# A perceptron stage with its second layer's products and turns in another order, one bias product, and a residual sum moved to Pool

**Profile.** The page is one execution under the profiler, slowest core; times in us unless marked ns, Lnnn a source line. Parts: engine busy times, 40 slices in busy tenths (PEclk is TensorE's granted clock), DMA queues, the critical chain, the costliest instruction groups (busy, mean ns, idle before and its releaser), DMA issues. The chain is left out here.

```text
span 2970.8 us, 53510 instructions
## 1 busy us (share of the span) xinstructions
PE 2721.8 (92%) x20496; PEld 1998.9 (67%) x20496; DVE 1830.0 (62%) x3098; ACT 1305.4 (44%) x2497; POOL 1521.2 (51%) x1420
## 2 busy tenths in 40 slices
PE   7999699999983899969999999999986989799999
PEld 6888577777762677745665666666545767678777
DVE  5443477777755756437777777777738887453453
ACT  1122266666653334316666666666642333122222
POOL 0000388888874444308888888888873443000000
PEclk9999799999995999979999999999987989899999
DMA  6553444444437898622323222232314330412210
GB/s 240 215 214 143 116 131 127 123 130 131 128 84 184 205 218 233 209 95 72 87 73 86 74 80 80 73 87 73 85 48 130 100 96 36 156 36 100 100 36 36
DMA packets 215197, 346.98 MB, mean 117 GB/s; under 512 B 37760, under 2 KB 122368, under 8 KB 214944
## 3 DMA queue, kind: packets, MB, share of 16 engines
q1 hardware_dynamic: 214944, 343.56, 39.2%
HBM read 215.48 MB, written 126.89 MB: 115 GB/s over the span
## 5 line engine op out<-in xcount | busy, mean ns | idle before, releaser
L788 DVE TENSOR_REDUCE cross_shift<-cross_mx 128x1 f32<-128x1024 f32 x512 | 590.2, 1210 | 129.3 <-PE cross_mx L578 129.3
L718 ACT ACTIVATE cross_weights<-cross_et 128x512 f32<-128x512 f32 x1024 | 536.9, 600 | 215.9 <-PE cross_et L604 209.2
L757 POOL TENSOR_TENSOR cross_chain<-cross_chain,cross_weights 128x1024 f32<-128x1024 f32 x192 | 456.5, 2409 | 0.0
L784 DVE CUSTOM_DVE_ANT_0 self_mx<-self_mx,self_tri 128x128 f32<-128x128 f32 (+7 forms) x512 | 372.2, 781 | 62.8 <-PE self_mx L578 55.8
L578 PE MATMUL cross_mx<-cross_k_stack,cross_q_stack 97*128 97x512 f32 x1024 | 366.5, 440 | 21.4 <-DMA cross_k_stack<-len_mask 19.4
L757 POOL TENSOR_TENSOR cross_chain<-cross_weights 128x1024 f32<-128x1024 f32 x128 | 312.4, 2441 | 134.8 <-ACT cross_weights L718 134.8
L718 ACT ACTIVATE self_weights<-self_et 128x512 f32<-128x512 f32 x576 | 296.2, 607 | 176.6 <-PE self_et L604 176.3
L604 PE MATMUL cross_et<-cross_q_stack,cross_k_stack 99*128 99x512 f32 x1024 | 332.4, 405 | 0.9 <-ACT cross_weights L718 0.6
L747 POOL TENSOR_TENSOR self_pair<-self_weights 128x896 f32<-128x896 f32 (+3 forms) x256 | 329.2, 1307 | 0.0
L578 PEld LDWEIGHTS cross_mx<-cross_k_stack,cross_q_stack 97*128 97x128 f32 x1024 | 167.0, 193 | 130.3 <-DVE cross_shift L788 67.3
L621 PE MATMUL cross_acc<-cross_weights,cross_v 128*32 128x256 f32 x4096 | 250.7, 386 | 0.0
(11 more groups left out here) (242 smaller groups left out, 4847.1 us busy)
## 6 DMA issues: line engine op xcount, KB each, us to landing
self_k_stack<-k_split SPq DMA_DIRECT2D x192, 128.0 KB
self_q_stack<-q_split SPq DMA_DIRECT2D x192, 128.0 KB
cross_k_stack<-k_split SPq DMA_DIRECT2D x192, 128.0 KB
cross_q_stack<-q_split SPq DMA_DIRECT2D x192, 128.0 KB
proj_raw<-in_xt SPq DMA_DIRECT2D x16, 1024.0 KB, 8.3
v_heads<-proj_v_batch SPq DMA_DIRECT2D x8, 2048.0 KB, 8.7
q_split<-proj_stage0hi SPq DMA_DIRECT2D x16, 512.0 KB, 3.6
q_split<-proj_stage0lo SPq DMA_DIRECT2D x16, 512.0 KB, 5.2
```

What stands on the lines that cost most here:

```text
L718: act.activation(pt[n % 2][buffer][:, at:at + width], scored(n, k)[:, 0:width], ACT.Exp, scale=SCALE)\
L757: pool.tensor_tensor(chain[n % 2][c][:, :], so_far[:, :], pt[n % 2][i][:, :], ALU.add).then_inc(sum_done, 1)
L784: dve.tensor_tensor_reduce(out=scores(n, j, 0, end), in0=scores(n, j, 0, end), in1=tri_sb[:, S - end:S], scale=-1.0, scalar=3e38, op0=ALU.add,
L788: dve.tensor_reduce(out, scores(n, j, 0, S), AX.X, ALU.max, negate=True).then_inc(mx_read, 1)
```

**Timings so far.**

- time, median of 3 runs: 2981.85 us (2979.92 to 2982.62)
- the profiled execution's own time: 2972.53 us
- its span: 2970.8 us
- granted TensorE clock, mean of the span: 0.948 of full speed
- whole span, busy: PE 92%, DVE 62%, ACT 44%, POOL 51%
- `mlp`, 2273 to 2340 us, busy us of 67: PE 61.11, DVE 58.14, ACT 25.01, POOL 30.51; clock 0.92
- 2340 to 2400, of 60: PE 53.78, DVE 50.87, ACT 21.37, POOL 27.64; clock 0.89
- 2400 to 2460, of 60: PE 53.47, DVE 51.41, ACT 21.92, POOL 26.45; clock 0.89
- 2460 to 2525, of 65: PE 58.64, DVE 47.86, ACT 22.35, POOL 24.95; clock 0.95
- first `up` product of the first unit starts: 2259.19 us
- first `down` product starts, first and third unit: 2273.50 us, 2339.97 us
- last `down` product starts: 2521.54 us

**Reference program.**

```python
mask0 = 1.0 - jnp.all(x == 0, axis=2, keepdims=True)
z = _mha(x, x, Wq1, Wk1, Wv1, mask0, causal=True)
x1 = _layernorm(x + z, ln1_g, ln1_b)
mask1 = 1.0 - jnp.all(x1 == 0, axis=2, keepdims=True)
z = _mha(x1, context, Wq2, Wk2, Wv2, mask1, causal=False)   # out = (score @ V) * mask1
x2 = _layernorm(x1 + z, ln2_g, ln2_b)
z = jnp.maximum(x2 @ fc1_w.T + fc1_b, 0.0) * mask0
z = (z @ fc2_w.T + fc2_b) * mask0
x3 = _layernorm(x2 + z, ln3_g, ln3_b)
# then, with H_real = x3 and H_fake = ctx_1024:
out = x3 + softmax(x3 @ ctx_1024.T) @ ctx_1024
```

**Change tried.** In the second layer the bias is added with one product of two rows (ones times the high and low parts of the bias) instead of two products with the unit matrix; the low part is moved to the second row by a DMA within the core's memory. TensorE makes the high products of tiles 0 and 1, then their low products, then the high products of tile 2, and so on, with the turns of the next unit between them. The mask `keep1` is multiplied into the reciprocals once, ahead of the loop. The first residual sum is split: VectorE still scales (`scale2`), with four buffers `zn` instead of two, and Pool adds the residual (`sum2`). The lists of VectorE, ScalarE and Pool are reordered to suit.

```diff
@@ -1426,9 +1426,10 @@
         w_hi = [s.sb(f"w_hi{i}", [P, ND, D], F32R) for i in range(2)]
         w_lo = [s.sb(f"w_lo{i}", [P, ND, D], F32R) for i in range(2)]
         b1_sb = s.sb("b1", [P, ND])
-        b2_sb = s.sb("b2", [P, D])
-        b2_part = [s.sb(f"b2{t}", [P, D], F32R) for t in ("hi", "lo")]
-        ident_r = s.sb("ident_r", [P, P], F32R)
+        b2_sb = s.sb("b2", [1, D])
+        b2_lo = s.sb("b2_lo", [1, D], F32R)
+        b2_rows = s.sb("b2_rows", [2, D], F32R)
+        ones_r = s.sb("ones_r", [2, P], F32R)
         half = s.sb("half", [P, 1])
         x1 = [s.sb(f"x1{i}", [P, D]) for i in range(R)]
         z = [s.sb(f"z{i}", [P, ND, P]) for i in range(R)]
@@ -1447,12 +1448,12 @@
         z_rows = [s.bank(f"z_rows{i}") for i in range(2)]
         den_sb = s.sb("den", [B * H, S])
         rden = s.sb("rden", [P, NC, B * H])
-        zn = [s.sb(f"zn{i}", [P, D]) for i in range(2)]
+        zn = [s.sb(f"zn{i}", [P, D]) for i in range(R)]
 
         consts_in, w_in, w_split_hi, w_split = (s.sem(n) for n in ("consts_in", "w_in", "w_split_hi", "w_split"))
         norm_in = [s.sem(f"norm_in{k}") for k in range(2)]
         ready = s.sem("ready")
-        b2_hi, b2_split = s.sem("b2_hi"), s.sem("b2_split")
+        b2_hi, b2_split, b2_in = s.sem("b2_hi"), s.sem("b2_split"), s.sem("b2_in")
         xz_in = [s.sem(f"xz_in{i}") for i in range(R)]
 
         y_done, stats_done, mv_done, ve_done, rstd_done, centred, xn_done, norm_done = (
@@ -1462,7 +1463,7 @@
         up_done, hid_done, hid_lo = s.sem("up_done"), s.sem("hid_done"), s.sem("hid_lo")
         down_done = s.sem("down_done")
         passed = s.sem("passed")
-        z_turned = s.sem("z_turned")
+        z_turned, kept = s.sem("z_turned"), s.sem("kept")
         den_in, den_turned, rden_done, zn_done = (s.sem(n) for n in ("den_in", "den_turned", "rden_done", "zn_done"))
         out = [s.sem(f"out{i}") for i in range(R)]
 
@@ -1479,9 +1480,6 @@
 
         def number(b, h, t):
             return NC * b + R * h + t
-
-
-        TURNS = ((0, 1), (2,), (3,), ())
 
         block = s.block()
 
@@ -1522,11 +1520,13 @@
             sp.dma_start(w_raw[:, :, :], w1.rearrange("(t p) n -> p t n", p=P)).then_inc(w_in, 16)
             load_norm(1)
             sp.dma_start(b1_sb[:, :], b1).then_inc(consts_in, 16)
-            sp.dma_start(b2_sb[:, :], b2.partition_broadcast(P)).then_inc(consts_in, 16)
+            sp.dma_start(b2_sb[:, :], b2.unsqueeze(0)).then_inc(consts_in, 16)
             sp.wait_ge(w_split, 1)
             sp.dma_start(w_raw[:, :, :], w2.rearrange("(t p) n -> p t n", p=P)).then_inc(w_in, 16)
             for t in range(R):
                 load(0, 1, t)
+            sp.wait_ge(b2_split, 1)
+            sp.dma_start(f32(b2_rows[1:2, :]), f32(b2_lo[:, :])).then_inc(b2_in, 16)
             batches(sp, batch)
             store(B - 1, 1, R - 1)
             for i in range(R):
@@ -1537,18 +1537,19 @@
             def reciprocals():
                 dve.wait_ge(den_turned, 1)
                 dve.reciprocal(rden[:, :, :], up[0][:, :].rearrange("p (c h) -> p c h", c=NC)).then_inc(rden_done, 1)
-
-            def sum2(b, h, t):
+                dve.wait_ge(rden_done, 1)
+                for b in range(B):
+                    heads = rden[:, :, b * H:(b + 1) * H]
+                    dve.tensor_tensor(heads, heads, keep1[:, NC * b:NC * (b + 1), :].broadcast_to([P, NC, H]), ALU.mult)\
+                       .then_inc(kept, 1)
+
+            def scale2(b, h, t):
                 n = number(b, h, t)
-                dve.wait_ge(xz_in[t], 32 * (2 * b + h + 1))
                 dve.wait_ge(z_turned, n + 1)
-                dve.tensor_tensor(zn[t % 2][:, :].rearrange("p (h k) -> p h k", h=H), z_rows[t % 2][:, :].rearrange("p (h k) -> p h k", h=H),
+                wait(dve, y_done[0], n - R + 1)
+                dve.tensor_tensor(zn[t][:, :].rearrange("p (h k) -> p h k", h=H), z_rows[t % 2][:, :].rearrange("p (h k) -> p h k", h=H),
                                   rden[:, R * h + t, b * H:(b + 1) * H].unsqueeze(2).broadcast_to([P, H, DK]), ALU.mult)\
                    .then_inc(zn_done, 1)
-                dve.wait_ge(zn_done, n + 1)
-                wait(dve, norm_done[0], n - R + 1)
-                dve.scalar_tensor_tensor(y[0][t][:, :], zn[t % 2][:, :], keep1[:, n, :],
-                                         x1[t][:, :], ALU.mult, ALU.add).then_inc(y_done[0], 1)
 
             def sum3(b, h, t):
                 n = number(b, h, t)
@@ -1592,30 +1593,45 @@
                     nxt = unit_after(b, h)
                     for f in range(ND):
                         if nxt:
-                            sum2(*nxt, f)
+                            scale2(*nxt, f)
                         hidden_lo(b, h, f)
-                        if nxt:
-                            stats_of(0, *nxt, f)
                         if f == 0 and unit_before(b, h):
                             centre(1, *unit_before(b, h), R - 1)
                         if nxt:
                             if f:
                                 centre(0, *nxt, f - 1)
+                        if nxt and f < R - 1:
+                            stats_of(0, *nxt, f)
                             moments(0, *nxt, f)
-                    for t in range(R):
-                        if nxt and t:
-                            for t2 in TURNS[t - 1]:
-                                turned_lo(*nxt, t2)
-                        sum3(b, h, t)
-                        if t:
-                            centre(1, b, h, t - 1)
-                        elif nxt:
-                            centre(0, *nxt, R - 1)
-                        stats_of(1, b, h, t)
-                        moments(1, b, h, t)
+                    sum3(b, h, 0)
+                    if nxt:
+                        stats_of(0, *nxt, R - 1)
+                        moments(0, *nxt, R - 1)
+                        centre(0, *nxt, R - 1)
+                    sum3(b, h, 1)
+                    stats_of(1, b, h, 0)
+                    moments(1, b, h, 0)
+                    stats_of(1, b, h, 1)
+                    moments(1, b, h, 1)
+                    if nxt:
+                        turned_lo(*nxt, 0)
+                        turned_lo(*nxt, 1)
+                    centre(1, b, h, 0)
+                    sum3(b, h, 2)
+                    if nxt:
+                        turned_lo(*nxt, 2)
+                    stats_of(1, b, h, 2)
+                    moments(1, b, h, 2)
+                    if nxt:
+                        turned_lo(*nxt, 3)
+                    centre(1, b, h, 1)
+                    sum3(b, h, 3)
+                    stats_of(1, b, h, 3)
+                    moments(1, b, h, 3)
+                    centre(1, b, h, 2)
 
             dve.memset(half[:, :], -0.5).then_inc(ready, 1)
-            dve.tensor_copy(ident_r[:, :], ident[:, :]).then_inc(ready, 1)
+            dve.memset(f32(ones_r[:, :]), 1.0).then_inc(ready, 1)
             def split_w(i):
                 dve.wait_ge(w_in, 16 * (i + 1))
                 dve.tensor_copy(w_hi[i][:, :, :], w_raw[:, :, :]).then_inc(w_split_hi, 1)
@@ -1625,10 +1641,13 @@
 
             dve.wait_ge(norm_in[0], 32)
             reciprocals()
-            dve.wait_ge(rden_done, 1)
+            dve.wait_ge(kept, B)
+            for t in range(2):
+                scale2(0, 0, t)
             for t in range(R):
-                sum2(0, 0, t)
                 stats_of(0, 0, 0, t)
+                if t + 2 < R:
+                    scale2(0, 0, t + 2)
                 moments(0, 0, 0, t)
                 centre(0, 0, 0, t)
             split_w(0)
@@ -1637,9 +1656,9 @@
             dve.wait_ge(norm_in[1], 32)
             dve.wait_ge(consts_in, 32)
             split_w(1)
-            dve.tensor_copy(b2_part[0][:, :], b2_sb[:, :]).then_inc(b2_hi, 1)
+            dve.tensor_copy(b2_rows[0:1, :], b2_sb[:, :]).then_inc(b2_hi, 1)
             dve.wait_ge(b2_hi, 1)
-            dve.tensor_tensor(b2_part[1][:, :], b2_sb[:, :], f32(b2_part[0][:, :]), ALU.subtract).then_inc(b2_split, 1)
+            dve.tensor_tensor(b2_lo[:, :], b2_sb[:, :], f32(b2_rows[0:1, :]), ALU.subtract).then_inc(b2_split, 1)
             batches(dve, batch)
             centre(1, B - 1, 1, R - 1)
 
@@ -1648,6 +1667,13 @@
             def rstd(k, b, h, t):
                 pool.wait_ge(ve_done[k], number(b, h, t) + 1)
                 pool.tensor_tensor(rs[k][t][:, 1:2], rs[k][t][:, 0:1], half[:, :], ALU.pow).then_inc(rstd_done[k], 1)
+
+            def sum2(b, h, t):
+                n = number(b, h, t)
+                pool.wait_ge(xz_in[t], 32 * (2 * b + h + 1))
+                pool.wait_ge(zn_done, n + 1)
+                wait(pool, norm_done[0], n - R + 1)
+                pool.tensor_tensor(y[0][t][:, :], zn[t][:, :], x1[t][:, :], ALU.add).then_inc(y_done[0], 1)
 
             def add_shift(k, b, h, t):
                 n = number(b, h, t)
@@ -1664,6 +1690,11 @@
```

(81 more changed lines are left out.)

**Outcome.** The edit saved 0.65% of the run time.

| | before | after |
|---|---|---|
| time, median | 2980.89 us (2979.17 to 2982.62, 4 runs) | 2961.53 us (2957.25 to 2965.49, 4 runs) |
| the profiled execution's own time | 2972.53 us | 2957.25 us |
| its span | 2970.8 us | 2955.5 us |
| granted TensorE clock, mean of the span | 0.948 | 0.953 |
| first `mlp` instruction on TensorE | 2224.24 us | 2227.23 us |

The ratio of the times is 0.9935 (95% interval 0.9916 to 0.9953): 19 us faster. In the two profiles the stage from its first `up` to its last `down` product shrinks from 262.35 to 242.38 us, by 20.0 us, and its prologue (first row to first `up`) grows from 34.95 to 36.87 us. The stage also begins 3.0 us later, behind code that the change does not touch, so the two spans differ by 15.3 us.

The account below looks back on a forecast made before the run. TensorE was taken to set the stage's pace, slowed by waits and the clock behind them. Gains of 7 + 12 + 9 + 10 less 9 gave 29 us, from 2981.85 to about 2953 us, range 2940 to 2969.

Parts of the forecast that it names:

- The bias (7 us): Second layer, TensorE's path: 32 bias products of 0.23 us go away, a gain of 7 us.
- the wait for low rows (12 us): Second layer: high products of two tiles ahead of the low ones cover nearly all 13.1 us of waits; gain 12 us.
- the waits for rows to be turned (9 us): TensorE's turns of the next unit's normalized rows come after more products, covering most of the remaining 9 us of waits.
- the clock (10 us): TensorE's slow clock behind its waits costs up to 22 us; 10 us taken as gained when the waits go.
- the new wait that was set against the gains (8 us): Third turn needs a low part now behind five VectorE operations: about 1 us per unit, 8 us lost.
- what sets the pace: TensorE sets the stage's pace, not at its peak: 33.2 us per half batch, 4.4 us of it missing through waits and clock.
- The relief of VectorE: VectorE loses 39.0 us of residual sums; Pool, busy under half the stage, takes 32 sums, some 45 us.
- the forecast's strongest way to the other side: Pool's sums collide with VectorE's centring; turns wait over 2 us per unit at low clock: about 2990 us; slower 0.03.
- The prologue was to lose 1 us: In the prologue of the stage, the change was to cost 1 us, set against the gains.
- The forecast's 0.15 us for a turn: Each of TensorE's 32 turns per half batch was taken as about 0.15 us at the full rate.
- its unit at the full rate: TensorE's half batch: 104 products 0.23 us apart and 32 turns would need 28.8 us, against 33.2 us.

**Why the prediction was right in the time, and where its terms were wrong.**

**The outcome.** The time fell from 2980.89 to 2961.53 us, ratio 0.9935, inside the forecast range of 2940 to 2969 us and about two thirds of the 29 us that the sum gave. The main cause is that TensorE's longest wait in a unit, for low hidden rows, fell from 2.0 to 1.1 us and that the half-rate stretch behind it went with it (granted clock 0.90 before, 1.00 after), so that a unit fell from 34.0 to 31.24 us. The whole gain takes both parts of the change. With TensorE's new order, the lists that were fitted to it and the two-row bias, but the residual sum on VectorE, the stage from first to last product was 253.4 us against 262.4 before; with the sum on Pool as well it was 242.4 us. With the sum on Pool alone, in TensorE's order of before, it was 283.7 us. So the move to Pool pays 11 us behind the new order, and costs 21 us without it. TensorE's new order with the old lists of the other engines was not run.

That the time came near the forecast is in part luck, since the terms were off both ways. The bias (7 us) gave nothing, the wait for low rows (12 us) gave 6.5 us and the waits for rows to be turned (9 us) gave 2.4 us; the clock (10 us) may have given up to 17 us, and the new wait that was set against the gains (8 us) did not come. In the mechanism the forecast had wrong what sets the pace: it was to be TensorE's own work, and after the change it is the hand-over between VectorE and Pool.

**The clock: right in kind, its size open.** The forecast took 10 us back from the slow clock. In a unit of before, some nine products and eight turns ran at half rate, 2.5 us of TensorE's time by their pitches; over seven units that is some 17 us. As a price this is an upper bound: three of these products and four of the turns, some 1.0 us, lie ahead of a 1.04 us wait for Pool, which would have been longer without them. No run held the clock and changed the waits. The same kernel with the sum on VectorE had units of both kinds, 34.05 us with a 2.4 us wait and a clock of 0.90, 31.02 us with 1.2 us and 0.94: of these 3.0 us the clock accounts for half (0.10 x 34.05 less 0.06 x 31.02 is 1.5 us) and the wait itself for 1.2 us.

In the changed kernel a slow stretch cost no time. One middle unit has a clock of 0.95; its window, and all that TensorE waited for in it:

```profile
...
2326.03:2357.32 31.29, 30.19 (x136) 22.61 (x134) 26.66 (x49) 12.70 (x20) 23.04 (x21) 0.95 0.33 102
...
```

```profile
...
PE mlp_down L1822 <- DVE mlp_hidlo L1588: 1.1, 1, 1.1
...
```

TensorE is busy 1.35 us longer than in the unit at full clock, the 1.3 us wait for Pool's rows is gone, and the unit takes 31.29 instead of 31.24 us. Nor does the length of the wait by itself tell whether the clock falls: with the bias over 128 rows, waits of 1.6 us left every middle unit at 1.00, and with the sum on VectorE the units with waits of 1.2 to 1.3 us had 0.94 and 0.95. What decides it stays open.

**The wait for low rows: 12 us forecast, 6.5 us measured.** The step that failed here is that more products ahead of the low ones cover the old wait. The wait fell from 13.1 to 6.6 us in all, since VectorE makes these low parts late again, held up by Pool: with Pool's sums cut to half their columns this wait was gone. Before, too, Pool had a hand in it: the last residual sum ahead of the low part that TensorE waited for took 1.76 us, beside 0.75 us for the one before it, while Pool added a shift.

```profile
...
2342.45 1.27 POOL L1660 TENSOR_TENSOR mlp_x<-mlp_y,mlp_shift 128x512 f32<-128x512 f32 x1
2342.51 1.76 DVE L1550 SCALAR_TENSOR_TENSOR mlp_y<-mlp_zn,all_keep,mlp_x 128x512 f32<-128x512 f32 x1
...
```

**The relief of VectorE: mostly lost.** The forecast let 39.0 us of sums leave VectorE and gave Pool room. Here are one unit's groups on VectorE (busy in all, mean of one in ns, idle time before them and what ended it), first before, then after:

```profile
...
L1574 DVE SCALAR_TENSOR_TENSOR mlp_y<-mlp_y,mlp_mv,mlp_gain 128x512 f32<-128x512 f32 x8 | 7.3, 908 | 0.0
...
L1550 DVE SCALAR_TENSOR_TENSOR mlp_y<-mlp_zn,all_keep,mlp_x 128x512 f32<-128x512 f32 x4 | 5.0, 1258 | 0.1
...
```

```profile
...
L1575 DVE SCALAR_TENSOR_TENSOR mlp_y<-mlp_y,mlp_mv,mlp_gain 128x512 f32<-128x512 f32 x8 | 9.4, 1176 | 0.0
L1563 DVE BATCH_NORM_STATS2 mlp_stats<-mlp_y 128x6 f32<-128x512 f32 x8 | 5.5, 688 | 3.0 <-POOL mlp_y L1676 3.0
...
```

The sums, 5.0 us, are gone, but the eight centrings take 9.4 instead of 7.3 us, and the statistics wait 3.0 us for Pool's sums. VectorE is busy 2.8 us less per unit, and waits 3.0 us for Pool. That Pool's sums would collide with the centring was the forecast's strongest way to the other side; they do, but the turns then wait 1.3 us per unit and not over 2. The collisions are seen in the timeline of after, a Pool sum and a centring that starts under it, and a centring by itself:

```profile
...
2371.25 1.61 POOL L1676 TENSOR_TENSOR mlp_y<-mlp_zn,mlp_x 128x512 f32<-128x512 f32 x1
...
2371.63 1.78 DVE L1575 SCALAR_TENSOR_TENSOR mlp_y<-mlp_y,mlp_mv,mlp_gain 128x512 f32<-128x512 f32 x1
...
2379.52 0.74 DVE L1575 SCALAR_TENSOR_TENSOR mlp_y<-mlp_y,mlp_mv,mlp_gain 128x512 f32<-128x512 f32 x1
...
```

The centring takes 1.78 us where it starts 0.38 us into a Pool sum, and 0.74 us at its shortest in this unit. The Trainium skill, SBUF — State Buffer, section "Who interferes with whom", says that a VectorE instruction with two inputs in that memory contends with a Pool instruction that reads it; this trace agrees, with 1.78 against 0.74 us.

**What sets the unit now.** The forecast sized a unit from TensorE's work. With Pool's sums cut to half their columns, TensorE's work untouched, the unit fell from 31.24 to 29.04 us, and there TensorE, busy 28.58 us of it, set the unit. The four sums in it shrank from 6.4 to 4.2 us and VectorE's busy time by 1.1 us (this group of the changed kernel had the 6.4 us):

```profile
...
L1676 POOL TENSOR_TENSOR mlp_y<-mlp_zn,mlp_x 128x512 f32<-128x512 f32 x4 | 6.4, 1599 | 1.4 <-issue 1.3
...
```

With TensorE's busy time cut by 1.1 us instead, by a bias product over 128 rows, the unit fell by only 0.1 us. VectorE and Pool hand the next unit's rows to each other (scale, sum, statistics, centre, shift), and that chain, not TensorE, is the unit's length, which is why the rest of the forecast gain did not come.

**The bias: 7 us forecast, none gained.** The forecast counted one product of 0.23 us in place of two. The product over two rows costs more: put alone into the kernel before, it made the last unit 0.4 us longer for four tiles, and made over 128 rows in the changed kernel it made that unit 1.5 us shorter. As time the two measured 1.0008 and 0.9924 (the changed kernel: 0.9935), no difference, since the other units wait anyway. The Trainium skill, TensorEngine Tiling (Array Packing), section "Key Properties", says that a change of tiling mode drains TensorE. The longer pitches around the two-row product (0.43 against 0.23 us) would fit that, but no run shows that this product changes the mode or that a drain is what makes them longer.

**The turns and the prologue: about as forecast in sum.** The forecast took 9 us from the waits for rows to be turned and gave 8 us back in a new one, for the low part of a later tile: net 1 us. The new wait did not come. The old ones, outside the prologue, fell from 8.9 to 6.5 us: the wait is gone in two units, and in the other five it was 0.9 to 1.3 us before and is 1.3 us after. The prologue was to lose 1 us and lost 1.9 us: Pool waits for its norm constants before and after (24.81 and 24.20 us), but after the change its sums stand behind that wait. With the sum on VectorE the prologue took 35.0 us, as before. The forecast's 0.15 us for a turn was too much: at the full clock their starts are 0.11 us apart, so its unit at the full rate was about 1 us shorter than the 28.8 us that it named, and the missing time larger.

**The balance.** TensorE's time per unit, as bookkeeping of where it went and not of what caused it: 2.5 us of clock, 0.9 us of low-row wait, less 0.3 us of turn wait and 0.4 us of bias (the last two from the traces of the changed kernel and of the small bias alone) gives 2.7 us, and the unit shrank by 2.74 us. Over seven units and the prologue that is 17 us; in the profiles the stage with its prologue lost 18.

**What to carry to other kernels.**

Price a wait of TensorE with what the clock does behind it, and with what waits behind that: here 2.0 us of waiting were followed by some 7 us at half rate, up to 2.5 us more, while a slow stretch ahead of another wait cost nothing. When work moves off a loaded engine, ask who waits for it at its new place: here the move alone lost 0.8%, and paid only together with another order on TensorE and in the lists. Before counting saved products, check by the waits that the engine that makes them sets the length of the loop.

**What was not expected of the hardware.**

A TensorE product over two rows, between products over 128, was followed by the next 0.43 us later instead of 0.23 us at the full clock, so it cost no less than the two full products that it replaced. Shortening Pool's sums by 2.2 us per unit shortened a loop in which TensorE was busy 92% of the time (28.84 of 31.24 us) by 2.2 us as well, and a unit in which TensorE ran at 0.95 of its clock took no longer than one at 1.00.
